# Second attention's projection: six of eight query tiles turned by a transposing DMA, key work shared out anew between ScalarE and VectorE

## The chip, the cores and the metric

The kernel runs on the 8 NeuronCores of one Trainium2 chip as one launch, every core with the same program. Two cores share one of the four batch elements; both compute its two attentions in full and each gives back half of the rows. No core waits for another. The time is the device time of one execution in microseconds, which is that of the slowest core; lower is better. Engines are named PE (TensorE), ACT (ScalarE), DVE (VectorE), POOL (GpSimd) and SP (SyncE, which here only issues DMAs).

## The reference, cut to what matters

One hybrid layer: four residual blocks, each behind a layernorm. The change lies in the third, attention B, in the part that makes queries and keys out of the normalized input `x` of 1024 tokens by 128:

```python
q = (xn @ Wq).reshape(b, n, h, dh).transpose(0, 2, 1, 3)      # h = 16 heads, dh = 64
kv = x @ Wkv
...
q = _l2norm(q) * q_scale
k = _l2norm(k) * k_scale
sim = jnp.einsum('bhid,bhjd->bhij', q, k) * SCALE
...
attn = jax.nn.softmax(sim, axis=-1)
out = jnp.einsum('bhij,bhjd->bhid', attn, v)
```

So each query and key row of 64 numbers per head is scaled to length one before the scores. The kernel holds queries and keys as two fp16 numbers each, a high part and what is left over (the low part), so that scores keep fp32-like accuracy.

## The kernel before, in words

The program runs in this order: attention A, a feed-forward block, attention B, a second feed-forward block. Attention B does its 16 heads in two halves of 8 (`hf` 0 and 1); each half is a projection, `project_b`, followed by the attention proper, `attend_b`. All engines have their order written out by hand, and semaphores (`s[...]`, those of the half) hold an instruction until what it needs is there. In the profile the projection of half 0 lies at 288 to 333 us and that of half 1 at 437 to 475 us.

`project_b` goes over 8 tiles of 128 tokens (`NT` = 8). For tile i:

- PE multiplies the tile with the weights of queries, keys and values (L1374, `project_tile`) into PSUM.
- ACT squares queries and keys (L1482), DVE sums the squares (L1560), ACT takes the root (L1498), DVE the reciprocal (L1568) and scales queries and keys (L1544, into `qn` and `kn`, both in `tb_full`). A third L1544 on DVE writes the high part of the keys in fp16 (`kp`, in `tb_lo`).
- POOL scales the queries per element (L1528, into `qc`), ACT makes their high part (L1495, `qp`, in `tb_hi`), and POOL the low parts of keys (L1516) and queries (L1521). The buffers `qp` and `kp` hold two tiles.
- PE turns the tile: eight 128x128 transposes (one a head, high and low part side by side) of the queries and eight of the keys, L1440, into `psS0` and `psS1`. The turned queries are copied to `tb_qa` by ACT (L1463); the turned keys to `tb_ka` by ACT for tiles 0, 2 and 4 (L1463) and by DVE for tiles 1, 3, 5, 6 and 7 (L1550).
- ACT and DVE also copy and split the values (L1473, L1554).

For every pair of tiles SP then issues copies from SBUF to SBUF of 256 KB each, on one queue: the high parts of the queries to `tb_qb` (L1421, called qb below), of the keys to `tb_kc` (L1426, kc), the low parts of the keys to `tb_kb` (L1427, kb), and the high parts of the keys once more into the lower half of `tb_ka` (L1414). Pairs are numbered 0 to 3; the last pair's qb and kc are made by ACT and DVE instead. PE's maxima of the scores (`max_scores_b`, L1312 to L1314) for query tiles 2 and 3 need qb and kc of pairs 0 and 1, those for query tile 4 need qb and kc of pair 2. They stand in PE's order after the turns; everything of the half follows behind them.

Of the kernel before, what the change touches and what calls it, by code (L numbers as in the profile page):

```python
# [18 lines left out]
ALU = mybir.AluOpType  # L19
# [4 lines left out]
P = 128  # L24
# [1149 lines left out]
def use(n, k):  # L1174
# [15 lines left out]
B_SEMS = ("rows_q rows rows0 rows1 rows2 rows_last proj q_sq k_sq summed rooted rn "  # L1190
          "q_normed k_normed q_scaled q_hi k_hi v_hi q_lo k_lo v_lo qa_turned ka_turned qa_done "
          "ka_done k_lo_moved k_hi_doubled m_loaded use_ready use_done s_ready exp_done null_sub null_exp null_parts "
# [185 lines left out]
def project_b(nc, block, t, d, hf):  # L1378
# [10 lines left out]
    qn, kn, qc = (t["full"][:, 2 * i:2 * i + 2, :].rearrange("p i (h e) -> p i h e", e=DB) for i in range(3))  # L1389
    qp = t["hi"][:, 0:4, :].rearrange("p a b -> p (a b)").rearrange("p (i h s e) -> p i h s e", i=2, s=2, e=DB)  # L1390
    kp = t["lo"][:, 0:4, :].rearrange("p a b -> p (a b)").rearrange("p (i h s e) -> p i h s e", i=2, s=2, e=DB)
# [6 lines left out]
    def _(sp):  # L1398
# [11 lines left out]
        def double(i):  # L1410
# [3 lines left out]
            sp.dma_start(t["ka"][DB:P, :, cols], t["ka"][0:DB, :, cols]).then_inc(s["k_hi_doubled"], 16)  # L1414

        for i in range(NT // 2):

            cols = slice(i * 2 * P, (i + 1) * 2 * P)
            if i < NT // 2 - 1:
                sp.wait_ge(s["qa_done"], 2 * i + 2)  # L1420
                sp.dma_start(t["qb"][0:DB, :, cols], t["qa"][0:DB, :, cols]).then_inc(s[f"rows{i}"], 16)  # L1421
            if i > 0:
                double(i - 1)
            sp.wait_ge(s["ka_done"], 2 * i + 2)
            if i < NT // 2 - 1:
                sp.dma_start(t["kc"][0:DB, :, cols], t["ka"][0:DB, :, cols]).then_inc(s[f"rows{i}"], 16)  # L1426
            sp.dma_start(t["kb"][0:DB, :, cols], t["ka"][DB:P, :, cols]).then_inc(s["k_lo_moved"], 16)  # L1427
        double(NT // 2 - 1)

    @block.tensor  # L1430
    def _(pe):
        m = nc.tensor
        def turn(k, j):

            pe.wait_ge(s[("q_lo", "k_lo")[j]], k + 1)
            if k > 0:
                pe.wait_ge(s[("qa_done", "ka_done")[j]], k)
            for n in range(HALF):
                src = (qp, kp)[j][:, k % 2, n, :, :].rearrange("p s e -> p (s e)")
                ins = m.transpose(psX[j][:, n, :], src, t["identh"][:])  # L1440
            ins.then_inc(s[("qa_turned", "ka_turned")[j]], 1)
# [16 lines left out]
    def _(act):  # L1458
        a = nc.scalar
        def take_turned(k, j):  # L1460
            n = ("qa", "ka")[j]
            act.wait_ge(s[n + "_turned"], k + 1)
            a.activation(t[n][:, :, k * P:(k + 1) * P], psX[j][:], ACT.Copy).then_inc(s[n + "_done"], 1)  # L1463

        def copy_query_rows(k):

            act.wait_ge(s["qa_done"], k + 1)
            cols = slice(k * P, (k + 1) * P)
            a.activation(t["qb"][0:DB, :, cols], t["qa"][0:DB, :, cols], ACT.Copy).then_inc(s["rows_q"], 1)
# [5 lines left out]
        for i in range(NT + 2):  # L1475
            if i < NT:
                for j, name in enumerate(("q_sq", "k_sq")):
# [4 lines left out]
                    a.activation(sq[:, i % 2, j], ps[j][i % 2][:], ACT.Square).then_inc(s[name], 1)  # L1482
            if 3 <= i <= NT and i % 2:
                take_turned(i - 3, 1)
            if 0 < i < NT:
                take_values(i)
            if 1 <= i <= NT:
                k = i - 1

                if k == NT - 1:  # L1490
                    take_turned(k - 1, 0)
                act.wait_ge(s["q_scaled"], k + 1)
                if k >= 2:
                    act.wait_ge(s["qa_turned"], k - 1)
                a.activation(qp[:, k % 2, :, 0, :], qc[:, k % 2], ACT.Copy).then_inc(s["q_hi"], 1)  # L1495
            if i < NT:
                act.wait_ge(s["summed"], i * 2 + 2)
                a.activation(root[:, i % 2], ss[:, i % 2], ACT.Sqrt).then_inc(s["rooted"], 1)  # L1498
            if i == 0:
                take_values(i)  # L1500
            if i >= 2 and i != NT:
                take_turned(i - 2, 0)
# [4 lines left out]
    def _(pool):  # L1507
# [3 lines left out]
        for i in range(NT + 1):  # L1511
            if i >= 1:
# [5 lines left out]
                if k == NT - 1:  # L1518
                    break
                pool.wait_ge(s["q_hi"], k + 1)  # L1520
                g.tensor_tensor(qp[:, k % 2, :, 1, :], qc[:, k % 2], qp[:, k % 2, :, 0, :], ALU.subtract)\  # L1521
                 .then_inc(s["q_lo"], 1)
# [9 lines left out]
    def _(dve):  # L1532
# [24 lines left out]
        for i in range(NT):  # L1557
# [5 lines left out]
            if i > 0:  # L1563
                split_values(i)
            if i >= 4 and i % 2 == 0:
                take_turned(i - 3)
            dve.wait_ge(s["rooted"], i + 1)
            v.reciprocal(rn[:, i % 2], root[:, i % 2]).then_inc(s["rn"], 1)  # L1568
            dve.wait_ge(s["rn"], i + 1)
            for j, (to, name) in enumerate(((qn, "q_normed"), (kn, "k_normed"))):  # L1570
# [24 lines left out]
def attend_b(nc, block, t, hf, last_out):  # L1595
# [30 lines left out]
    def _(pe):  # L1626
# [80 lines left out]
        for (h, k), n in zip(first, OUT_STEPS):  # L1707
# [502 lines left out]
```

## Time and profile before

| | |
|---|---|
| median of 3 runs | 629.62 us (628.93 to 630.44) |
| profiled execution | 629.45 us |
| its span on the slowest core (core 7) | 627.6 us |
| other cores | 621.7 to 626.4 us |
| busy share of the span | PE 84%, DVE 74%, ACT 67%, POOL 47% |
| the two projections of attention B, up to the first L1312 of query tile 4 | 288.5 to 332.75 and 437 to 474.75 us |

The busy shares are means over stages with different limits. Within the projections no engine computes all the time, and the rows below are taken from there: timelines by engine (start, duration, engine, line, operation, and in brackets how long the engine had idled and what released it), and the DMA views, which give sizes, packets and the time from an issue to the landing of its data. Times in rows are counted from the start of the span.

### The profile page before, as it was taken

Reading aid. Unit: us, or ns where it says so; the run is one execution under the profiler, and the core shown is the slowest. Engines: PE = TensorE matmul, PEld = TensorE weight load, DVE = VectorE, ACT = ScalarE, POOL = GpSimd, SP = SyncE. Lnnn points to the kernel's source line nnn. Section 1 sums busy time; section 2 is a strip of 40 time slices with the busy share of each in tenths; the row PEclk is TensorE's granted clock in tenths of the full one; section 3 lists DMA queues with packets and bytes.
Section 4 is the critical chain, followed back from the end, with each engine's and each line's share of the span. In section 5 each row is a group of like instructions: output and inputs, shape, how many; then the busy total and the mean of one; then the engine's idle time right before and its main releaser. Section 6 shows DMA issues by size and latency. Waiting matters only on the chain. (4 is left out here: it accounts for less than half of the span.)

```text
span 627.6 us, 15741 instructions; the slowest of 8 cores (621.7 to 627.6 us)
## 1 busy us (share of the span) xinstructions
PE 528.8 (84%) x6254; PEld 325.5 (52%) x6254; DVE 465.9 (74%) x845; ACT 419.0 (67%) x823; POOL 294.0 (47%) x381
## 2 busy tenths in 40 slices
PE   3258998998899878787778999998869899999965
PEld 2102232333233333553345888986437888989844
DVE  4597889998999014675986789886985389997375
ACT  2502788797888862445782798998784388889641
POOL 4120444555455531522870565654780165655163
PEclk9755799999999998697995899999996899999998
DMA  4485101000000009203254000001165000000610
GB/s 116 151 144 145 65 7 37 3 1 3 2 3 7 2 1 332 71 2 65 55 111 95 2 3 3 4 5 42 38 116 102 3 2 4 2 5 2 194 76 18
DMA packets 28282, 32.02 MB, mean 51 GB/s; under 512 B 6317, under 2 KB 23863, under 8 KB 27455
## 3 DMA queue, kind: packets, MB, share of 16 engines
q1 hardware_dynamic: 28209, 31.01, 19.9%
q8 instruction: 51, 0.84, 0.6%
q14 instruction: 22, 0.18, 0.1%
HBM read 21.63 MB, written 1.84 MB: 37 GB/s over the span
## 5 line engine op out<-in xcount | busy, mean ns | idle before, releaser
L912 ACT ACTIVATE aa_prob<-aa_psS 128x512 f32<-128x512 f32 x256 | 139.6, 596 | 55.9 <-PE aa_psS L1027 54.1
L930 DVE TENSOR_REDUCE aa_mx<-aa_psM 128x2 f32<-128x1024 f32 x128 | 148.4, 1218 | 16.3 <-PE aa_psM L1034 15.5
L1817 POOL TENSOR_TENSOR tb_lo<-tb_full,tb_hi 128x512 f16<-128x512 f32 x64 | 73.9, 1157 | 78.1 <-ACT tb_full L1762 77.5
L1762 ACT ACTIVATE tb_hi<-b_psS 128x512 f16<-128x512 f32 x144 | 87.9, 610 | 29.0 <-PE b_psS L1652 23.6
L1337 DVE TENSOR_REDUCE tb_nm<-b_psM 128x1 f32<-128x512 f32 (+7 forms) x128 | 91.8, 751 | 14.8 <-PE b_psM L1314 13.7
L1034 PE MATMUL aa_psM<-aa_k,aa_q 48*128 48x512 bf16 x256 | 77.4, 432 | 23.7 <-DVE aa_mx L930 12.2
L1651 PE MATMUL b_psS<-tb_qa,tb_ka 128*128 128x128 f16 x576 | 89.1, 222 | 2.7 <-ACT tb_full L1762 0.6
L870 POOL TENSOR_TENSOR aa_prob<-aa_prob,aa_near 128x256 f32<-128x256 f32 x64 | 46.7, 730 | 93.4 <-ACT aa_prob L912 93.3
L1652 PE MATMUL b_psS<-tb_qb,tb_kb 94*128 94x128 f16 x576 | 88.8, 222 | 0.0
L1762 ACT ACTIVATE tb_full<-b_psS 128x512 f32<-128x512 f32 x144 | 88.0, 611 | 0.0
L1027 PE MATMUL aa_psS<-aa_q,aa_k 51*128 51x512 bf16 x256 | 81.6, 397 | 4.2 <-DMA aa_q<-aa_mT 4.2
L1838 DVE TENSOR_TENSOR tb_lo<-tb_full,tb_hi 128x512 f16<-128x512 f32 x80 | 55.9, 700 | 17.6 <-ACT tb_full L1762 17.2
L1686 PE MATMUL b_psO<-tb_v,tb_hi 128*128 128x65 f16 x576 | 66.5, 194 | 0.9 <-POOL tb_lo L1817 0.9
L1688 PE MATMUL b_psO<-tb_v,tb_lo 128*128 128x65 f16 x576 | 66.7, 194 | 0.0
L1687 PE MATMUL b_psO<-tb_v,tb_hi 128*128 128x64 f16 x576 | 66.4, 192 | 0.0
L1312 PE MATMUL b_psM<-tb_kc,tb_qb 91*128 91x512 f16 x192 | 54.3, 359 | 5.2 <-DVE tb_nm L1337 2.6
L1651 PEld LDWEIGHTS b_psS<-tb_qa,tb_ka 128*128 128x128 f16 x576 | 55.5, 99 | 5.6 <-ACT tb_full L1762 3.8
L1652 PEld LDWEIGHTS b_psS<-tb_qb,tb_kb 94*128 94x128 f16 x576 | 56.9, 99 | 0.0
L1686 PEld LDWEIGHTS b_psO<-tb_v,tb_hi 128*128 128x128 f16 x576 | 54.2, 98 | 4.5 <-ACT tb_full L1762 1.0
L1687 PEld LDWEIGHTS b_psO<-tb_v,tb_hi 128*128 128x128 f16 x576 | 53.0, 98 | 0.8 <-issue 0.3
L1688 PEld LDWEIGHTS b_psO<-tb_v,tb_lo 128*128 128x128 f16 x576 | 53.0, 97 | 0.0
L1091 PE MATMUL aa_psO<-aa_prob,aa_vst 128*32 128x256 f32 (+1 forms) x576 | 42.2, 376 | 1.3 <-ACT aa_oT L901 1.3
(253 smaller groups left out, 1072.1 us busy)
## 6 DMA issues: line engine op xcount, KB each, us to landing
tw<-in_tw_dram SPq DMA_DIRECT2D x2, 2048.0 KB, 12.5
perm<-in_perm_dram SPq DMA_DIRECT2D x1, 2048.0 KB, 11.7
tb_kb<-tb_ka SPq DMA_DIRECT2D x8, 256.0 KB, 4.7
tb_ka<-tb_ka SPq DMA_DIRECT2D x8, 256.0 KB, 4.2
tb_qa<-in_tw_dram SPq DMA_DIRECT2D x1, 2048.0 KB, 9.6
tb_ka<-in_tw_dram SPq DMA_DIRECT2D x1, 2048.0 KB, 17.1
parts<-pa_parts SPq DMA_DIRECT2D x6, 256.0 KB, 2.4
tb_qb<-tb_qa SPq DMA_DIRECT2D x6, 256.0 KB, 3.5
```

What stands on the lines that cost most here:

```text
L912: nc.scalar.activation(prob[:, kb % 4, h, half * 512:half * 512 + 512], psS[(at * 4 + 2 * half + h) % 3][:], ACT.Exp).then_inc(exp_done, 1)
L930: v.tensor_reduce(mx[:, tile % 2, :, tile // 2], psM[which][:].rearrange("p (h q) -> p h q", h=2), AX.X, ALU.max, negate=True).then_inc(us ...
L1027: mm.matmul(psS[at % 3][:], head(k, rows[h], i * 2 + h, kb * P, (kb + 1) * P), head(q, rows[h], i * 2 + h, half * 512, half * 512 + 512), ...
L1034: return mm.matmul(psM[which][:, h * 512:h * 512 + 512], head(q, qk_rows[h], p * 2 + h, qb * P, (qb + 1) * P), head(k, qk_rows[h], p * 2 + ...
L1337: ins = v.tensor_reduce(nm[:, q:q + 1], M[:, col:col + (q + 1) * P], AX.X, ALU.max, negate=True)
L1651: m.matmul(out, row("ka", P, n, *keys), row("qa", P, n, *queries), start=True, stop=False)
L1652: ins = m.matmul(out, row("kb", B_ROWS, n, *keys), row("qb", B_ROWS, n, *queries), start=False, stop=(q != kb))
L1686: m.matmul(out, hi[:, r, cols], v1, start=False, stop=False, skip_group_check=True)
L1687: m.matmul(out[:, 0:DB], hi[:, r, cols], v2, start=False, stop=False, skip_group_check=True)
L1688: ins = m.matmul(out, lo[:, r, cols], v1, start=False, stop=(q == kb), skip_group_check=True)
L1762: a.activation(to[:, r, :], psS[(par + u) % 2][:], ACT.Exp).then_inc(s["exp_done"], 1)
L1817: p.tensor_tensor(lo[:, r, :], full[:, r, :], hi[:, r, :], ALU.subtract).then_inc(s["lo_pool"], 1)
```

## The change

The queries of tiles 0 to 5 (`BY_DMA` = 6) are no longer turned by PE and copied by ACT. SP issues a transposing DMA for each, straight from `tb_hi` to `tb_qa`. Each of these waits for the low part of its tile (`q_lo`) and for the landing of the one before it (`qa_moved`, 16 a landing). `qp` now holds three tiles instead of two, and the high part of tile k waits for the landing of transpose k-3. Tiles 6 and 7 go by PE and ACT as before. Further, ACT copies the turned keys of tiles 0 to 5 (before: 0, 2 and 4), and makes the high part of the keys of odd tiles out of `kn` (before: DVE for all tiles, out of PSUM).

```diff
+BY_DMA = 6
...
-    qp = t["hi"][:, 0:4, :].rearrange("p a b -> p (a b)").rearrange("p (i h s e) -> p i h s e", i=2, s=2, e=DB)
+    q_flat = t["hi"][:].rearrange("p a b -> p (a b)")
+    qp = q_flat.rearrange("p (i h s e) -> p i h s e", i=3, s=2, e=DB)
+    q_rows = q_flat.rearrange("p (i w) -> p i w", i=3)
...
+        def turn(k):
+
+            if k > 0:
+                sp.wait_ge(s["qa_moved"], 16 * k)
+            sp.wait_ge(s["q_lo"], k + 1)
+            sp.dma_start_transpose(t["qa"][:, :, k * P:(k + 1) * P], q_rows[:, k % 3, :]).then_inc(s["qa_moved"], 16)
+
+        turn(0)
+        turn(1)
         for i in range(NT // 2):
 
             cols = slice(i * 2 * P, (i + 1) * 2 * P)
+            if 2 * i + 2 < BY_DMA:
+                turn(2 * i + 2)
             if i < NT // 2 - 1:
-                sp.wait_ge(s["qa_done"], 2 * i + 2)
+                sp.wait_ge(s["qa_moved"], 16 * (2 * i + 2))
                 sp.dma_start(t["qb"][0:DB, :, cols], t["qa"][0:DB, :, cols]).then_inc(s[f"rows{i}"], 16)
...
             sp.dma_start(t["kb"][0:DB, :, cols], t["ka"][DB:P, :, cols]).then_inc(s["k_lo_moved"], 16)
+            if 2 * i + 3 < BY_DMA:
+                turn(2 * i + 3)
         double(NT // 2 - 1)
...
+            if j == 0 and k < BY_DMA:
+                return
             pe.wait_ge(s[("q_lo", "k_lo")[j]], k + 1)
...
-            if 3 <= i <= NT and i % 2:
+            if 3 <= i <= NT:
                 take_turned(i - 3, 1)
...
+                if k % 2:
+                    act.wait_ge(s["k_normed"], k + 1)
+                    if k >= 2:
+                        act.wait_ge(s["ka_turned"], k - 1)
+                    a.activation(kp[:, k % 2, :, 0, :], kn[:, k % 2], ACT.Copy).then_inc(s["k_hi"], 1)
                 act.wait_ge(s["q_scaled"], k + 1)
-                if k >= 2:
-                    act.wait_ge(s["qa_turned"], k - 1)
-                a.activation(qp[:, k % 2, :, 0, :], qc[:, k % 2], ACT.Copy).then_inc(s["q_hi"], 1)
+                if k >= 3:
+
+                    act.wait_ge(s["qa_moved"], 16 * (k - 2))
+                a.activation(qp[:, k % 3, :, 0, :], qc[:, k % 2], ACT.Copy).then_inc(s["q_hi"], 1)
...
-            if i >= 4 and i % 2 == 0:
-                take_turned(i - 3)
...
-            scaled_rows(kp[:, i % 2, :, 0, :], i, 1, "k_hi")
+            if i % 2 == 0:
+                dve.wait_ge(s["k_normed"], i + 1)
+                if i >= 2:
+                    dve.wait_ge(s["ka_turned"], i - 1)
+                scaled_rows(kp[:, i % 2, :, 0, :], i, 1, "k_hi")
...
-        take_turned(NT - 3)
         take_turned(NT - 2)
```

SP's queue from the first pair's copies on, before (qb, kc, kb of pair 0; qb and the doubling of keys, then kc and kb of pair 1):

```order
L1421 DMA tb_qb<-tb_qa 64x8x256
L1426 DMA tb_kc<-tb_ka 64x8x256
L1427 DMA tb_kb<-tb_ka 64x8x256
L1421 DMA tb_qb<-tb_qa 64x8x256
L1414 DMA tb_ka<-tb_ka 64x8x256
L1426 DMA tb_kc<-tb_ka 64x8x256
L1427 DMA tb_kb<-tb_ka 64x8x256
```

The same stretch of SP's queue after the change:

```order
L1424 DMA_TRANSPOSE tb_qa<-tb_hi 128x8x128 x3
L1435 DMA tb_qb<-tb_qa 64x8x256
L1440 DMA tb_kc<-tb_ka 64x8x256
L1441 DMA tb_kb<-tb_ka 64x8x256
L1424 DMA_TRANSPOSE tb_qa<-tb_hi 128x8x128 x2
L1435 DMA tb_qb<-tb_qa 64x8x256
L1417 DMA tb_ka<-tb_ka 64x8x256
L1440 DMA tb_kc<-tb_ka 64x8x256
L1441 DMA tb_kb<-tb_ka 64x8x256
L1424 DMA_TRANSPOSE tb_qa<-tb_hi 128x8x128
```

Transposes 0 to 2 stand ahead of the first pair's three copies, 3 and 4 behind them, and 5 behind the four copies of the second round; pair 2's qb and kc follow behind transpose 5.

DVE's work for tiles 4 and 5, before (L1560 sums squares, L1554 splits values, L1550 copies turned keys, L1544 to `tb_lo` is the keys' high part):

```order
L1560 TENSOR_REDUCE tb_ss<-tb_sq 128x8 x2
L1554 TENSOR_TENSOR tb_v<-b_psO,tb_v 128x512
L1550 COPY tb_ka<-b_psS 128x8x128
L1568 RECIPROCAL tb_rn<-tb_root 128x16
L1544 SCALAR_TENSOR_TENSOR tb_full<-tb_rn,b_psM 128x512 x2
L1544 SCALAR_TENSOR_TENSOR tb_lo<-tb_rn,b_psM 128x8x64
L1560 TENSOR_REDUCE tb_ss<-tb_sq 128x8 x2
L1554 TENSOR_TENSOR tb_v<-b_psO,tb_v 128x512
L1568 RECIPROCAL tb_rn<-tb_root 128x16
L1544 SCALAR_TENSOR_TENSOR tb_full<-tb_rn,b_psM 128x512 x2
L1544 SCALAR_TENSOR_TENSOR tb_lo<-tb_rn,b_psM 128x8x64
```

DVE's work for the same two tiles after the change:

```order
L1585 TENSOR_REDUCE tb_ss<-tb_sq 128x8 x2
L1579 TENSOR_TENSOR tb_v<-b_psO,tb_v 128x512
L1591 RECIPROCAL tb_rn<-tb_root 128x16
L1569 SCALAR_TENSOR_TENSOR tb_full<-tb_rn,b_psM 128x512 x2
L1569 SCALAR_TENSOR_TENSOR tb_lo<-tb_rn,b_psM 128x8x64
L1585 TENSOR_REDUCE tb_ss<-tb_sq 128x8 x2
L1579 TENSOR_TENSOR tb_v<-b_psO,tb_v 128x512
L1591 RECIPROCAL tb_rn<-tb_root 128x16
L1569 SCALAR_TENSOR_TENSOR tb_full<-tb_rn,b_psM 128x512 x2
```

The copy of turned keys and the odd tile's high part are gone from DVE; both stand in ACT's order now, where the copies of turned queries of tiles 0 to 5 are gone.

## Rows read from the trace of the kernel before

**Rows 1.** Timeline of PE, half 0: first L1312 of query tile 4, first scores.

```profile
332.75 0.69 PE L1312 MATMUL b_psM<-tb_kc,tb_qb 91*128 91x512 f16 x2 [1.33 <-DMA tb_kc<-tb_ka]
...
344.70 0.31 PE L1651 MATMUL b_psS<-tb_qa,tb_ka 128*128 128x128 f16 x1
```

**Rows 2.** Timeline of PE, half 1: first L1312 of query tile 4.

```profile
474.75 0.69 PE L1312 MATMUL b_psM<-tb_kc,tb_qb 91*128 91x512 f16 x2 [0.87 <-DMA tb_kc<-tb_ka]
```

**Rows 3.** Windows, half 1: stretch, length, busy us (count) of PE, PEld, DVE, ACT, POOL; PEclk, DMA share, GB/s.

```profile
474.70:496.00 21.30, 21.08 (x242) 18.89 (x243) 5.66 (x13) 7.87 (x15) 1.16 (x6) 0.73 0.21 41
```

**Rows 4.** Timeline of SP's queue, half 0: copies of pair 2, the last doubling.

```profile
325.95 0.59 SPq L1421 DMA_DIRECT2D tb_qb<-tb_qa  x1
326.58 0.62 SPq L1414 DMA_DIRECT2D tb_ka<-tb_ka  x1
327.96 0.59 SPq L1426 DMA_DIRECT2D tb_kc<-tb_ka  x1
328.60 1.36 SPq L1427 DMA_DIRECT2D tb_kb<-tb_ka  x1
...
339.85 0.59 SPq L1414 DMA_DIRECT2D tb_ka<-tb_ka  x1
```

**Rows 5.** DMA issues at 325 to 330 us: KB each, us from issue to landing.

```profile
tb_qb<-tb_qa SPq DMA_DIRECT2D x1, 256.0 KB, 3.4
tb_ka<-tb_ka SPq DMA_DIRECT2D x1, 256.0 KB, 4.2
tb_kc<-tb_ka SPq DMA_DIRECT2D x1, 256.0 KB, 4.7
...
tb_kb<-tb_ka SPq DMA_DIRECT2D x1, 256.0 KB, 5.4
```

**Rows 6.** Timeline of SP's queue, half 1, and landing of that copy: pair 2's kc.

```profile
470.00 0.59 SPq L1426 DMA_DIRECT2D tb_kc<-tb_ka  x1
...
tb_kc<-tb_ka SPq DMA_DIRECT2D x1, 256.0 KB, 4.6
```

**Rows 7.** L1421 alone, the instructions of that line, all six copies: us to landing.

```profile
DMA to landing us min/median/max: 3.4/3.5/3.6
```

**Rows 8.** DMA queue at 327.5:333, then at 20:24: packets, MB, share of 16 engines.

```profile
q1 hardware_dynamic: 1986, 0.99, 98.6%
...
q1 hardware_dynamic: 747, 1.34, 88.5%
```

**Rows 9.** Timeline of POOL: queries' low part of tiles 0, 1; both halves.

```profile
297.21 1.16 POOL L1521 TENSOR_TENSOR tb_hi<-tb_full,tb_hi 128x512 f16<-128x512 f32 x1
...
301.79 1.15 POOL L1521 TENSOR_TENSOR tb_hi<-tb_full,tb_hi 128x512 f16<-128x512 f32 x1
...
440.84 1.15 POOL L1521 TENSOR_TENSOR tb_hi<-tb_full,tb_hi 128x512 f16<-128x512 f32 x1 [1.55 <-ACT tb_hi L1495]
...
444.38 1.15 POOL L1521 TENSOR_TENSOR tb_hi<-tb_full,tb_hi 128x512 f16<-128x512 f32 x1
```

**Rows 10.** Timeline of DVE, half 1, tiles 4 and 5, and the next pair's start.

```profile
452.86 0.68 DVE L1550 COPY tb_ka<-b_psS 128x1024 f16<-128x1024 f16 x1
...
455.06 0.69 DVE L1544 SCALAR_TENSOR_TENSOR tb_lo<-tb_rn,b_psM 128x512 f16<-128x512 f32 x1
...
457.29 0.69 DVE L1554 TENSOR_TENSOR tb_v<-b_psO,tb_v 128x512 f16<-128x512 f32 x1 [0.35 <-ACT tb_v L1473]
...
461.90 0.68 DVE L1550 COPY tb_ka<-b_psS 128x1024 f16<-128x1024 f16 x1
```

**Rows 11.** Timeline of PE and of ACT, half 1: a turn held by DVE's copy; a query copy.

```profile
453.69 0.61 PE L1440 MATMUL b_psS<-wb_identh,tb_lo 128*128 128x128 f16 x8 [2.38 <-DVE tb_ka L1550]
...
452.50 1.01 ACT L1463 ACTIVATE tb_qa<-b_psS 128x1024 f16<-128x1024 f16 x1
```

**Rows 12.** Groups by line at 288.5:344.7, POOL: count, busy us, mean ns, idle before.

```profile
L1528 POOL TENSOR_TENSOR tb_full<-tb_full,c 128x512 f32<-128x512 f32 x8 | 10.1, 1268 | 9.0 <-DVE tb_full L1544 9.0
L1516 POOL TENSOR_TENSOR tb_lo<-tb_full,tb_lo 128x512 f16<-128x512 f32 x8 | 9.2, 1156 | 0.4
```

More of the change, by code:

```diff
@@ L1190 @@
 B_SEMS = ("rows_q rows rows0 rows1 rows2 rows_last proj q_sq k_sq summed rooted rn "
-          "q_normed k_normed q_scaled q_hi k_hi v_hi q_lo k_lo v_lo qa_turned ka_turned qa_done "
+          "q_normed k_normed q_scaled q_hi k_hi v_hi q_lo k_lo v_lo qa_turned ka_turned qa_done qa_moved "
           "ka_done k_lo_moved k_hi_doubled m_loaded use_ready use_done s_ready exp_done null_sub null_exp null_parts "
@@ L1433, in turn @@
         def turn(k, j):
+            if j == 0 and k < BY_DMA:
+                return
             pe.wait_ge(s[("q_lo", "k_lo")[j]], k + 1)
-            if k > 0:
-                pe.wait_ge(s[("qa_done", "ka_done")[j]], k)
+            before = k - (1 - j) * BY_DMA
+            if before > 0:
+                pe.wait_ge(s[("qa_done", "ka_done")[j]], before)
             for n in range(HALF):
-                src = (qp, kp)[j][:, k % 2, n, :, :].rearrange("p s e -> p (s e)")
+                src = (qp[:, k % 3], kp[:, k % 2])[j][:, n, :, :].rearrange("p s e -> p (s e)")
                 ins = m.transpose(psX[j][:, n, :], src, t["identh"][:])
@@ L1461, in take_turned @@
             n = ("qa", "ka")[j]
-            act.wait_ge(s[n + "_turned"], k + 1)
+            act.wait_ge(s[n + "_turned"], k + 1 - (1 - j) * BY_DMA)
             a.activation(t[n][:, :, k * P:(k + 1) * P], psX[j][:], ACT.Copy).then_inc(s[n + "_done"], 1)
         def copy_query_rows(k):
-            act.wait_ge(s["qa_done"], k + 1)
+            act.wait_ge(s["qa_done"], k + 1 - BY_DMA)
             cols = slice(k * P, (k + 1) * P)
@@ L1500, in _ @@
                 take_values(i)
-            if i >= 2 and i != NT:
+            if i > NT:
                 take_turned(i - 2, 0)
@@ L1520, in _ @@
                 pool.wait_ge(s["q_hi"], k + 1)
-                g.tensor_tensor(qp[:, k % 2, :, 1, :], qc[:, k % 2], qp[:, k % 2, :, 0, :], ALU.subtract)\
+                g.tensor_tensor(qp[:, k % 3, :, 1, :], qc[:, k % 2], qp[:, k % 3, :, 0, :], ALU.subtract)\
                  .then_inc(s["q_lo"], 1)
@@ L1576, in _ @@
                 scaled_rows(to[:, i % 2], i, j, name)
-            dve.wait_ge(s["k_normed"], i + 1)
-            if i >= 2:
-                dve.wait_ge(s["ka_turned"], i - 1)
-            scaled_rows(kp[:, i % 2, :, 0, :], i, 1, "k_hi")
+            if i % 2 == 0:
[3 more added lines that the diff above has]
+                scaled_rows(kp[:, i % 2, :, 0, :], i, 1, "k_hi")
             if i == 0:
                 split_values(i)
-        take_turned(NT - 3)
         take_turned(NT - 2)
         dve.wait_ge(s["q_hi"], NT)
-        v.tensor_tensor(qp[:, 1, :, 1, :], qc[:, 1], qp[:, 1, :, 0, :], ALU.subtract).then_inc(s["q_lo"], 1)
+        v.tensor_tensor(qp[:, (NT - 1) % 3, :, 1, :], qc[:, 1], qp[:, (NT - 1) % 3, :, 0, :], ALU.subtract).then_inc(s["q_lo"], 1)
         copy_key_rows(NT - 2)
@@ L1633, in scores @@
             if n == u == 0:
-                pe.wait_ge(s["qa_done"], NT)
+                pe.wait_ge(s["qa_done"], NT - BY_DMA)
+                pe.wait_ge(s["qa_moved"], 16 * BY_DMA)
                 pe.wait_ge(s["k_lo_moved"], 16 * NT // 2)
@@ L1712, in _ @@
                 if n and step == 0:
-                    pe.wait_ge(s["qa_done"], NT)
+                    pe.wait_ge(s["qa_done"], NT - BY_DMA)
                     pe.wait_ge(s["ka_done"], NT)
```

## The prediction

> **What bounds the kernel now.** The change touches only the two projections of attention B, so I looked for what each of them hands on last. The timeline of PE shows it: the maxima of query tile 4 begin at 332.75 us in half 0 and 474.75 us in half 1, both times after idling (1.33 and 0.87 us) for a DMA into `tb_kc` [rows 1, 2]. That DMA is the kc of pair 2. It was issued at 327.96 and landed 4.7 us later, at 332.66; in half 1 at 470.00 plus 4.6, 474.6 [rows 4 to 6]. So **the landing of pair 2's kc is the end of each projection**. What follows is passed on whole: in half 1 PE is busy for 21.08 of the next 21.3 us [rows 3]; in half 0 PE goes through the maxima to the first scores at 344.70, and the other thing these need, the last doubling of keys, is issued at 339.85 [rows 1, 4], lands within 4.2 us [rows 5] and hangs on the same queue behind kb, so it moves along with kc.
>
> What sets kc's issue now is computing. For tiles 4 and 5 of half 1, DVE goes from one copy of turned keys to the next in 461.90 - 452.86 = 9.04 us with only 0.35 us of waiting [rows 10], and PE's turn of the keys waits 2.38 us for that copy [rows 11].
>
> **The change part by part.**
>
> *DVE and ACT.* DVE loses four high parts of keys at 0.69 us and three copies of turned keys at 0.68 us per half [rows 10]: 4 x 0.69 + 3 x 0.68 = 4.8 us. ACT loses six copies of queries and gains three of keys of the same shape (1.01 us each [rows 11]) and four high parts (bounded by DVE's 0.69): -6.1 + 3.0 + 2.8 = -0.3 us, nothing. The pair that took 9.04 us would take 9.04 - 0.68 - 0.69 - 0.35 = 7.3 us on DVE. POOL, whose work is unchanged, needs 1.27 + 1.16 + 1.15 = 3.58 us a tile, 7.2 a pair [rows 9, 12], so it is next but doesn't yet stop DVE. If nothing else were late, each half would gain at most about **4.8 us**. The six turns taken off PE (0.61 us each [rows 11]) save nothing: PE waits there.
>
> *The transposes.* In exchange six DMAs stand in SP's queue, each waiting for the one before it to land, and pair 2's qb waits for all six. Behind a waiting SP stand the copies of every pair. So I walk that chain from issue to landing, with three prices.
>
> A copy of 256 KB alone lands 3.5 us after its issue [rows 7]. When the queue is full, 1986 packets take 5.5 us x 16 engines x 98.6%, which is 43.7 ns for a packet of 498 bytes [rows 8]; 512 packets on 16 engines are **1.4 us of service**, so 2.1 us of the 3.5 are fixed. Copies issued close together are served one after another: the four of rows 5 were issued at 325.95, 326.58, 327.96 and 328.60 [rows 4] and landed at 329.35, 330.78, 332.66 and 334.0, 1.3 to 1.9 us apart.
>
> The trace of before has no transposing DMA, so its service w must be bounded. Lower end: it moves as many bytes as a copy, 1.4 us. Upper end: its output falls into short runs. One head's 128 tokens are 256 bytes in a row of `tb_qa`, so 256 KB are 1024 runs. The price of a packet falls slowly with size: packets of mostly 2 KB (1.34 MB in 747, mean 1794 bytes) cost 4 us x 16 x 88.5% / 747 = 75.8 ns [rows 8]; with 43.7 ns at 498 bytes that is 0.0248 ns a byte, hence 37.7 ns at 256 bytes and w = 1024 x 37.7 / 16 = **2.4 us**. If the pieces were 128 bytes, 34.5 ns x 2048 / 16 = 4.4 us. I take 2.4, from the run length that the code shows, and keep 1.0 (cheaper than a copy, which no row excludes) and 4.4 for the range.
>
> The chain, from the issue of transpose 1 to the landing of pair 2's kc, 0.07 us (an estimate) for each hand-over by semaphore:
> - transposes 1 and 2, each alone: 2 x (2.1 + w) + 0.07;
> - transpose 3 is issued when 2 has landed, but behind qb, kc and kb of pair 0, which SP issued right behind 2: 3 x 1.4 + w;
> - transpose 4 alone: 2.1 + w + 0.07;
> - transpose 5 behind qb, the doubling, kc and kb of the second round: 4 x 1.4 + w;
> - then qb, the doubling and kc of pair 2: 0.07 + 2.1 + 3 x 1.4.
>
> Sum: **22.6 + 5w**. Transpose 1 is issued when tile 1's low part is ready (301.79 + 1.15 = 302.9 in half 0, 444.38 + 1.15 = 445.5 in half 1) and transpose 0, issued at 298.4 and 442.0, has landed [rows 9]. With w = 2.4 a lone transpose takes 4.5 us, so transpose 1 goes at 303.0 and at 446.65. With 22.6 + 12.05 = 34.65 the kc lands at 337.65 instead of 332.66 (**+5.0**) and at 481.3 instead of 474.6 (**+6.7**).
>
> *The other added wait.* ACT makes the high part of tile k only when transpose k-3 has landed, and ACT's squares and roots of later tiles stand behind that. With w = 2.4 transposes 2, 3 and 4 land at about 312, 319 and 323 us, about when ACT gets to tiles 5, 6 and 7 at the faster pace. I cost it at nothing; DVE and POOL then run dry, but what waits last is SP's chain anyway.
>
> Sum against the profiled execution: 629.45 + 11.7 = **641 us**. The median of the runs, 629.62, is 0.2 above that execution.
>
> *Weighed against the notes.* The row says 1.4 us of service for a plain copy of these bytes [rows 7, 8]. The Trainium skill, page "Advanced Engine Details and Errata", section "X-Bar Transpose (TRN2)", says a transposing DMA on this chip is as fast as a regular one; by that the sum would be the 630 us of the second rival. No run here shows it yet. The skill's page "VectorE: DVE Perf Modes", section "The three transpose paths", speaks against the change: a 128x128 transpose takes 390 ns on TensorE and 1309 ns by DMA. Here PE does eight in 0.61 us [rows 11], well below that page's figure for TensorE. If its DMA figure held for each of the eight blocks in turn, w would be an estimated 10.5 us and the sum 22.6 + 52.5 = 75 us a half, about 738 us in all.
>
> **The rivals.**
>
> *Faster: the chain keeps ahead of DVE.* Per half the kc lands 22.6 + 5w after transpose 1's issue (303.0 and 445.6 for a small w). Both halves together break even at 748.6 + 45.2 + 10w = 332.66 + 474.6, so w = **1.34 us** decides it. With w = 1.0 the kc lands at 330.6 and 473.2: 626.0 us. The other way there is that transposes don't queue behind the copies: at a lone 3.5 us each the chain is 5 x 3.57 + 6.3 = 24.2 us, the kc lands at 327.2 and 469.8, DVE's 4.8 us are got back in both halves, and the time is about **620 us**. For it: a lone copy lands in 3.5 us, under the 3.65 us a tile that DVE would then take. Against it: the four landings 1.3 to 1.9 us apart, and that w = 1.34 is below the price of a plain copy.
>
> *No change.* At w = 1.4, a plain copy's price, the kc lands at 302.9 + 0.1 + 29.6 = 332.6 and 475.2: 0 and +0.6, **630 us**. For it: the bytes are the same. Against it: the runs are half as long.
>
> *Much slower: the DMA writes short pieces.* At 128 bytes, w = 4.4 and a lone transpose takes 6.5 us; transpose 1 goes at 305.0 and 448.6, the chain is 44.6, the kc lands at 349.6 and 493.2, +17 and +18.6: **665 us**; with shorter pieces it grows without bound. Then ACT stalls at tile 6 too, but in the shadow of the chain. For it: the source rows lie across partitions, so the DMA must take them apart somewhere. Against it: nothing in the trace. That SP is held longer by such an issue than the 0.6 us of a copy [rows 4] would act the same way.
>
> That the change doesn't do what it says is hardly open: the order of SP's queue has six transposes per half.
>
> **How the numbers follow.** A difference of 0.2%, 1.3 us, is about what measurements of this kernel can tell from none. I give the forecast (w from 1.8 to 3.5, 634 to 655 us) 0.52, the faster rival 0.24, no change 0.09, the much slower one 0.15. So faster is 0.24, same 0.09, slower 0.52 + 0.15 = 0.67. The range must leave out no more than 2 in 10: 621 leaves out only the best end of the faster rival, 664 the dear part of the slow one. The forecast's own range is 634 to 655.
>
> **What would show it.** In the profile after: (1) transposes alone (0 to 2) land 4 to 5 us after their issue, 3 and 5 after more, since copies lie ahead; 3.5 us for all of them is the faster rival, over 6 the slow one. (2) SP waits before each of L1424, and pair 2's kc is issued 4 to 7 us later than before, counted from the first query low part. (3) PE's first L1312 of query tile 4 waits for `tb_kc` far longer than 1.3 us, with DVE idle too. (4) DVE's pair of tiles 4 and 5 takes 7.3 to 7.6 us. The prediction is wrong if (1) fails, or if the maxima of tile 4 no longer wait for a DMA.

## The result, and the profile after

The changed kernel took 634.83 us (median of 5 runs, 632.68 to 653.87) against 629.08 us for the kernel before beside it (5 runs, 628.59 to 630.44): ratio 1.0083, 95% interval 1.0054 to 1.0112. So it is slower, by 5 to 6 us where 11.7 were forecast. A run in which the cores of one die show a lower granted clock and a longer span, as that of 653.87 us, counts in the medians and not in the ratios. The profiled run took 634.83 us with a span of 633.0 us on its slowest core, core 1; the rows below are that core's.

The timeline of PE, at the first L1313 (L1312 before) of query tile 4 in half 0 and half 1, and of DVE in the same places, answers to [rows 1, 2]:

```profile
332.76 0.69 PE L1313 MATMUL b_psM<-tb_kc,tb_qb 91*128 91x512 f16 x2 [5.64 <-DMA tb_kc<-tb_ka]
...
480.13 0.69 PE L1313 MATMUL b_psM<-tb_kc,tb_qb 91*128 91x512 f16 x2 [8.14 <-DMA tb_kc<-tb_ka]
...
333.59 1.70 DVE L1338 TENSOR_REDUCE tb_nm<-b_psM 128x1 f32<-128x640 f32 x2 [5.93 <-PE b_psM L1315]
...
480.97 1.70 DVE L1338 TENSOR_REDUCE tb_nm<-b_psM 128x1 f32<-128x640 f32 x2 [8.43 <-PE b_psM L1315]
```

PE waits 5.64 and 8.14 us for pair 2's kc where it waited 1.33 and 0.87, and DVE is idle beside it, for 5.93 and 8.43 us: no computing holds PE up, the copy is late. The stamps of half 0 look equal to before (332.76 and 332.75), but the cores don't start the projection at one time. So from here on each half is measured from the start of POOL's first low part of its queries [rows 9] to this row of PE, as a mean over the eight cores: before 35.25 and 34.18 us, now 37.01 and 36.62. That is +1.8 and +2.4 us, **4.2 of the 5 to 6 us**. From the first scores of half 0 to half 1 it took 88.97 us before and 89.90 now, another 0.9; half 1's first stretch differs by 0.85 us, with 5 cores of 8 at 8.51 us instead of 6.81 where 1 core was before. In these cores PE's granted clock falls to 0.50, the lower of its two levels, in a part of that stretch; in the others it stays at 1.00. The windows of core 1 just before and in it (busy us and count of PE, PEld, DVE, ACT, POOL; PEclk; DMA share; GB/s):

```profile
434.00:437.00 3.00, 1.14 (x9) 0.56 (x6) 2.75 (x7) 0.86 (x3) 0.03 (x1) 1.00 0.66 164
437.00:440.40 3.40, 3.40 (x5) 1.35 (x4) 2.46 (x4) 1.20 (x2) 2.39 (x2) 0.50 0.54 130
```

On the chip of e11 and e12 below, that stretch is equally long for both kernels on all cores, so these 0.85 us are not put down to the change.

SP's queue, half 0, with the transposes (L1424) among the copies, answers to [rows 4]; columns are start and the time that SP spent on the issue:

```profile
301.49 4.67 SPq L1424 DMA_TRANSPOSE tb_qa<-tb_hi  x2
306.21 0.71 SPq L1435 DMA_DIRECT2D tb_qb<-tb_qa  x1
306.98 0.61 SPq L1440 DMA_DIRECT2D tb_kc<-tb_ka  x1
307.63 1.32 SPq L1441 DMA_DIRECT2D tb_kb<-tb_ka  x1
309.14 6.68 SPq L1424 DMA_TRANSPOSE tb_qa<-tb_hi  x2
315.87 0.60 SPq L1435 DMA_DIRECT2D tb_qb<-tb_qa  x1
316.52 0.77 SPq L1417 DMA_DIRECT2D tb_ka<-tb_ka  x1
317.34 1.13 SPq L1440 DMA_DIRECT2D tb_kc<-tb_ka  x1
318.51 1.41 SPq L1441 DMA_DIRECT2D tb_kb<-tb_ka  x1
320.01 3.06 SPq L1424 DMA_TRANSPOSE tb_qa<-tb_hi  x1
325.81 0.60 SPq L1435 DMA_DIRECT2D tb_qb<-tb_qa  x1
326.46 0.62 SPq L1417 DMA_DIRECT2D tb_ka<-tb_ka  x1
327.12 1.20 SPq L1440 DMA_DIRECT2D tb_kc<-tb_ka  x1
```

Transpose 1 goes at 301.49, transpose 5 at 320.01, and pair 2's qb at 325.81, when transpose 5 has landed, 5.8 us after its issue. Then kc, issued at 327.12, lands after 5.5 us at 332.6. The DMA view of 301.4 to 304.6 us holds transpose 1 and nothing else; below it stand the landing times of all twelve transposes (the instructions of L1424) and of pair 2's copies:

```profile
q1 hardware_dynamic: 1056, 0.26, 41.8%
...
tb_qa<-tb_hi SPq DMA_TRANSPOSE x1, 3.0
...
DMA to landing us min/median/max: 3.0/3.5/7.0
...
tb_qb<-tb_qa SPq DMA_DIRECT2D x1, 256.0 KB, 3.5
tb_ka<-tb_ka SPq DMA_DIRECT2D x1, 256.0 KB, 4.3
tb_kc<-tb_ka SPq DMA_DIRECT2D x1, 256.0 KB, 5.5
```

One transpose is 1056 packets that fill 41.8% of 16 engines for 3.2 us: 3.2 x 16 x 0.418 / 1056 = 20.3 ns for a packet of 256 bytes, and 3.2 x 0.418 = **1.34 us of service**. Alone it lands in 3.0 us, less than a copy's 3.5 [rows 7]. Behind copies its packets take longer, 23 to 42 ns for transposes 3 and 5 over the eight cores; but 28 of these 32 land 0.8 to 1.2 us after the copy ahead of them, and 4 after 2.5 us, so in the queue too most of them cost no more than 1.34 us.

### The profile page after: what moved, and what is told of

Its sections match the earlier page's. It is cut to its first block and busy times, and to the rows that moved or that the text cites. A ratio compares the mean times of both kernels' runs of the same rounds, so it can differ in the third digit from the quotient of the medians.

```text
span 633.0 us, 15546 instructions; the slowest of 8 cores (629.2 to 633.0 us)
## 1 busy us (share of the span) xinstructions
PE 521.8 (82%) x6158; PEld 318.5 (50%) x6158; DVE 458.0 (72%) x831; ACT 418.4 (66%) x825; POOL 292.8 (46%) x381
## 5 line engine op out<-in xcount | busy, mean ns | idle before, releaser
L1034 PE MATMUL aa_psM<-aa_k,aa_q 48*128 48x512 bf16 x256 | 77.7, 433 | 23.6 <-DVE aa_mx L930 12.2
L1313 PE MATMUL b_psM<-tb_kc,tb_qb 91*128 91x512 f16 x192 | 54.5, 360 | 22.5 <-DMA tb_kc<-tb_ka 19.5
## 6 DMA issues: line engine op xcount, KB each, us to landing
perm<-in_perm_dram SPq DMA_DIRECT2D x1, 2048.0 KB, 11.7
```

The source lines that it names most:

```text
L1034: return mm.matmul(psM[which][:, h * 512:h * 512 + 512], head(q, qk_rows[h], p * 2 + h, qb * P, (qb + 1) * P), head(k, qk_rows[h], p * 2 + ...
```

## The experiments

My theory after the result: pair 2's kc still ends each projection, and what it costs is the services and landings that stand ahead of it in SP's queue. Rivals: the new sharing of the keys is what costs; or something that has nothing to do with the queue, such as ScalarE's new wait. The experiments ran on three other chips, on which the kernel before itself took longer (medians 646.49, 646.27 and 645.22 us), about half of it because PE's granted clock in the attention was lower there; the last section shows it. Each kernel's time is compared with the runs of before on its own chip. The stretches of the projections tell more than the totals: of both kernels they agree on two chips within 1.3 us (the first two rows and the last two). "kc" is from POOL's first low part to PE's first matmul on pair 2's kc, "scores" from there to the first scores of half 0, all in us, means of eight cores.

| kernel | transposes a half | kc, half 0 | kc, half 1 | scores | median | ratio to before (95%) |
|---|---|---|---|---|---|---|
| before, first chip | 0 | 35.25 | 34.18 | 11.86 | 629.08 | |
| changed, first chip | 6 | 37.01 | 36.62 | 11.94 | 634.83 | 1.0083 (1.0054 to 1.0112) |
| e1 keys only | 0 | 32.97 | 33.36 | 11.98 | 642.72 | no interval; before 646.49 |
| e2 transposes only | 6 | 38.99 | 38.15 | 11.95 | 653.96 | 1.0150 (1.0035 to 1.0266) |
| e3 transpose 5 ahead | 6 | 37.51 | 36.73 | 11.94 | 650.75 | 1.0106 (0.9937 to 1.0276) |
| e4 reorder | 6 | 31.83 | 31.65 | 15.51 | 643.27 | no interval; before 646.49 |
| e5 keys, kc ahead | 0 | 31.80 | 31.32 | 12.23 | 639.04 | 0.9885 (0.9862 to 0.9908) |
| e6 reorder 2 | 6 | 31.85 | 31.64 | 13.96 | 643.23 | 0.9937 (0.9906 to 0.9967) |
| e7 four by DMA | 4 | 32.96 | 32.74 | 11.94 | 642.82 | 0.9939 (0.9918 to 0.9960) |
| e8 two by DMA | 2 | 32.18 | 31.60 | 11.95 | 640.11 | 0.9899 (0.9876 to 0.9921) |
| e9 two, kc ahead | 2 | 30.39 | 29.79 | 12.35 | 638.92 | no interval; before 645.22 |
| e10 five by DMA | 5 | 34.30 | 33.91 | 11.94 | 644.99 | 1.0047 (0.9970 to 1.0124) |
| e11 before, again | 0 | 36.52 | 33.86 | 11.86 | 644.70 | 0.9966 (0.9881 to 1.0051) |
| e12 changed, again | 6 | 37.37 | 37.10 | 11.95 | 644.88 | 1.0062 (0.9993 to 1.0131) |

### The two parts, one at a time

e1 is the kernel before with the change's work on the keys alone; the first diff is its part on ScalarE. e2 is the changed kernel with the old work on the keys, of which the second diff shows VectorE's part.

```diff
-            if 3 <= i <= NT and i % 2:
+            if 3 <= i <= NT:
                 take_turned(i - 3, 1)
...
+                if k % 2:
...
+                    a.activation(kp[:, k % 2, :, 0, :], kn[:, k % 2], ACT.Copy).then_inc(s["k_hi"], 1)
```

```diff
+            if i >= 4 and i % 2 == 0:
+                take_turned(i - 3)
...
-            if i % 2 == 0:
-                dve.wait_ge(s["k_normed"], i + 1)
...
-                scaled_rows(kp[:, i % 2, :, 0, :], i, 1, "k_hi")
+            dve.wait_ge(s["k_normed"], i + 1)
...
+            scaled_rows(kp[:, i % 2, :, 0, :], i, 1, "k_hi")
...
+        take_turned(NT - 3)
```

> Before, with only the key work shared out anew (ScalarE copies turned keys 0 to 5 and makes odd tiles' high parts); queries still go by PE and ScalarE. Theory (the loss is the DMA queue ahead of pair 2's kc): no loss of the size of the change; ScalarE now carries about 4.2 us a tile (3.5 before plus 0.45 for keys and 0.26 for high parts) against 4.5 us a tile that the pair took, so 627 to 631 us. Rival (the new sharing itself is what costs): 633 us or more, with VectorE waiting for ScalarE's high parts.

> The changed kernel with the old sharing of the key work: only the six transposing DMAs are left of the change. Theory: pair 2's kc still stands behind six transposes and seven copies in one queue, so 634 to 637 us, the changed kernel's time, although VectorE has 4.8 us more work per half. Rival (the sharing costs): back to 629 us.

PE at the first matmul on pair 2's kc, half 0: first e1 (core 4), then e2 (core 0).

```profile
337.01 0.69 PE L1312 MATMUL b_psM<-tb_kc,tb_qb 91*128 91x512 f16 x2 [1.02 <-DMA tb_kc<-tb_ka]
```

```profile
335.44 0.69 PE L1313 MATMUL b_psM<-tb_kc,tb_qb 91*128 91x512 f16 x2 [3.83 <-DMA tb_kc<-tb_ka]
```

The two parts pull in opposite directions. The keys alone bring kc to 33.0 and 33.4 us, 2.3 to 3.6 us earlier than before in half 0 and 0.5 to 0.8 in half 1; the transposes alone make it 39.0 and 38.2, later by 2.5 to 3.7 and by 4.0 to 4.3 (the two ends are the two profiles of before). The first rival falls: the new sharing of the keys pays, and the transposes spend more than it earns. e2 also missed its theory, by which the queue alone sets the time whatever VectorE does: its kc is 1.6 to 2.0 us later than with both parts together in half 0, and 1.0 to 1.5 in half 1. Transpose 3 stands behind pair 0's kc in SP's queue, and with the old work on the keys SP issues that kc 13.7 us after POOL's first low part instead of 11.2 (half 0).

### What in the queue costs

e3 issues transpose 5 right behind transpose 4, so ahead of pair 1's copies:

```diff
             if 2 * i + 2 < BY_DMA:
                 turn(2 * i + 2)
+            if i == 1:
+                turn(5)
...
-            if 2 * i + 3 < BY_DMA:
-                turn(2 * i + 3)
+            if i == 0:
+                turn(3)
```

e4 writes SP's order out and puts the kb copies (`move_low`) and doublings of pairs 0 to 2 behind pair 2's qb and kc (`move_queries`, `move_keys`):

```diff
+        for k in range(3):
+            turn(k)
+        move_queries(0)
+        move_keys(0)
+        turn(3)
+        turn(4)
+        move_queries(1)
+        move_keys(1)
+        turn(5)
+        move_queries(2)
+        move_keys(2)
+        for i in range(3):
+            move_low(i)
+        sp.wait_ge(s["k_lo_moved"], 16 * 3)
...
+        move_low(3)
+        double(3)
```

> The changed kernel with transpose 5 issued right behind transpose 4, ahead of the second round's four copies. Theory: transpose 5 lands about 3 us after its issue instead of 5.8 to 7.0, but the four copies it overtook now stand between it and pair 2's qb and kc; the queue's service ahead of kc is the same, only the idle stretch while SP waits for transpose 5 goes: 1 to 3 us a half, 629 to 633 us. If the chain of landings alone decided (rival), the whole wait of 6 us a half would go: 622 to 624 us.

> The changed kernel with SP's queue in another order: the copies that only the scores need (kb of pairs 0 to 2 and the doublings) behind pair 2's kc; before it stand only transposes and the qb and kc of pairs 0 to 2. Theory (queue ahead of kc): kc lands 6 to 8 us earlier per half, PE's maxima of query tile 4 no longer wait for a DMA but for the last tiles' work, 617 to 622 us, faster than before. Rival (the transposes' own latency, six in a row, decides): no better than 632 us.

e3 left kc where it was, 37.5 and 36.7 us, so its theory (1 to 3 us earlier) and its rival (6) both missed. Pair 1's copies now stand behind transpose 5, and the last of them, kb, lands at 32.3 and 31.5 us instead of 29.1 and 28.8 in e12. Behind it SP no longer waits for a transpose, and kc lands 5.1 us after that kb instead of 8.1 and 8.2: what was gained behind it was lost ahead. e4 took four copies away from ahead of kc, and kc came 5 to 6 us earlier than in e3 and e12, where 6 to 8 were expected; PE still waits for it. In half 0 most of that was then lost again: the first scores come 15.5 us after kc's first matmul instead of 11.9. PE's first scores on core 6, and SP's queue just ahead of them:

```profile
351.97 0.27 PE L1693 MATMUL b_psS<-tb_qa,tb_ka 128*128 128x128 f16 x1 [3.50 <-DMA tb_qb<-tb_turned]
```

```profile
332.26 4.33 SPq L1442 DMA_DIRECT2D tb_kb<-tb_ka  x3
340.56 2.33 SPq L1460 DMA_DIRECT2D tb_ka<-tb_ka  x3
342.94 1.43 SPq L1442 DMA_DIRECT2D tb_kb<-tb_ka  x1
348.42 0.59 SPq L1417 DMA_DIRECT2D tb_ka<-tb_ka  x1
```

The last kb now stands behind a wait for the first three, so the last doubling goes only at 348.42, and the scores wait 3.5 us; the row names the DMA that came last of several. e6 issues all four kb copies first and then the four doublings:

```diff
-        sp.wait_ge(s["k_lo_moved"], 16 * 3)
-        for i in range(3):
+        move_low(3)
+        sp.wait_ge(s["k_lo_moved"], 16 * 4)
+        for i in range(4):
             cols = pair(i)
             sp.dma_start(t["ka"][DB:P, :, cols], t["ka"][0:DB, :, cols]).then_inc(s["k_hi_doubled"], 16)
-        move_low(3)
-        double(3)
```

> The changed kernel, with SP's copies reordered: of every pair only qb and kc are issued between the transposes, and all four kb copies and all four doublings come behind pair 2's kc, the four kb copies first. In the run with the earlier form of this order, half 0's first scores waited 3.5 us for the last doubling, which came late because the last kb copy stood behind a wait for the other three. Theory: pair 2's kc stays at 31.5 to 32.5 us after POOL's first low part in both halves, the first scores of half 0 no longer wait for a doubling by more than 0.5 us, and the time is 3 to 4 us below that earlier order, 0.985 to 0.995 of the kernel before. Rival (what is gained at pair 2's kc is taken back in half 0 by something else, such as the clock or VectorE's work behind it): the time stays within 1.5 us of the earlier order, at 0.993 to 1.000 of the kernel before, with the doublings on time.

```profile
350.97 0.26 PE L1692 MATMUL b_psS<-tb_qa,tb_ka 128*128 128x128 f16 x1 [1.82 <-DMA tb_ka<-tb_ka]
```

That row is core 0's. The wait fell from 3.5 to 1.5 to 2.0 us, not to under 0.5, and with medians of 643.23 against 643.27 us, on two chips on which before differs by 0.2 us, the time was not 3 to 4 us better: my expectation missed. The doublings still hold up the scores, now as the last of eight copies in a row; part of what kc gains is paid by what was pushed behind it. Even so e6, with all six transposes, is 0.6% faster than before (0.3 to 0.9%). Six transposes lose in the order that the change gave the queue, and not in every order.

### How many transposes are paid for

e7, e8 and e10 transpose four, two and five tiles by DMA; the rest goes through PE and ScalarE as before. This is e7; e8 and e10 have 2 and 5 for the 4, and in e10 pair 2's qb waits for both.

```diff
-BY_DMA = 6
+BY_DMA = 4
...
-                sp.wait_ge(s["qa_moved"], 16 * (2 * i + 2))
+                if 2 * i + 2 <= BY_DMA:
+                    sp.wait_ge(s["qa_moved"], 16 * (2 * i + 2))
+                else:
+                    sp.wait_ge(s["qa_done"], 2 * i + 2 - BY_DMA)
...
-            if i > NT:
+            if i - 2 >= BY_DMA and i != NT:
                 take_turned(i - 2, 0)
```

> The changed kernel with four tiles of queries transposed by DMA in place of six; tiles 4 and 5 go through PE and ScalarE as before. Theory (serial services of the transposes between pair 0's and pair 2's copies): pair 2's queue has no transposes 4 and 5 ahead, but kc of pair 1 still comes behind transpose 3; pair 2's kc 34 to 35.5 us after POOL's first low part (33 with none, 37 to 37.5 with six), time 0.995 to 1.004 of the kernel before. Rival (each transpose costs the same wherever it stands): 35.5 to 36.2 us, two thirds of the way from none to six, and 1.003 to 1.010 of the kernel before.

> The changed kernel with only tiles 0 and 1 of the queries transposed by DMA. Theory: both transposes run where the DMA engines carry nothing else and long before the copies that end the projection; pair 2's kc 32.7 to 33.7 us after POOL's first low part, as with the key sharing alone, and a time of 0.990 to 0.999 of the kernel before. Rival (each transpose costs the same wherever it stands): 34.2 to 34.8 us and 0.998 to 1.004.

> The changed kernel with five tiles transposed by DMA; tile 5 goes through PE and ScalarE as before. With four, pair 2's kc came 33.0 and 32.7 us after POOL's first low part, with six 37 us. Theory (each of transposes 4 and 5 is paid in full, being serial with pair 2's copies): 34.5 to 35.5 us and 0.998 to 1.004 of the kernel before. Rival (only the last transpose is paid, since it alone is issued behind pair 1's copies and everything of pair 2 waits for its landing; the fourth and earlier lie under the pace of VectorE and POOL): 32.7 to 33.5 us and 0.992 to 0.998.

By number of transposes, kc comes at 33.0 and 33.4 us (none, e1), 32.2 and 31.6 (two), 33.0 and 32.7 (four), 34.3 and 33.9 (five), 37.0 to 37.4 and 36.6 to 37.1 (six). So **transpose 4 costs 1.2 to 1.3 us and transpose 5 another 2.7 to 3.2**, while four leave kc about where none has it. I had expected four to cost 1 to 2.5 us already and two to cost nothing; two brought kc 0.8 and 1.8 us forward. The first four are not without a price: from two to four, kc loses 0.8 and 1.1 us. With none or two, pair 2's qb goes out when PE and ScalarE have turned its queries (26.1 and 25.9 us with none, 25.3 and 24.7 with two), and the doubling and kc follow it. With four it goes out earlier, at 24.4 and 23.6, and SP then waits for the landing of pair 1's kb, at 27.8 and 27.5. The first four thus save about as much as they cost.

Transpose 4 costs about its service, 1.34 us, or what SP spends on its issue, 1.2 to 1.8 us; no run tells these apart. Transpose 5 costs more than twice that, and SP's queue shows why. These rows of e10 (core 0) answer to those of the changed kernel above from 318.51 on:

```profile
319.81 1.54 SPq L1445 DMA_DIRECT2D tb_kb<-tb_ka  x1
321.44 1.51 SPq L1439 DMA_DIRECT2D tb_qb<-tb_qa  x1
325.60 0.59 SPq L1417 DMA_DIRECT2D tb_ka<-tb_ka  x1
326.23 0.64 SPq L1444 DMA_DIRECT2D tb_kc<-tb_ka  x1
```

With five, pair 2's qb goes out right behind pair 1's kb, and SP waits for that kb to land before it issues the doubling, then kc. With six, qb waits for transpose 5, which lands 1.3 and 1.4 us after that kb (means of the two halves). Then the issue of qb, 0.6 us, stands ahead of the doubling, and its data ahead of kc's: kc lands 5.4 us after its issue instead of 4.4. In all that is 2.9 to 3.1 us. e10 rules out both a price per transpose (that would be 0.7 us each) and the last transpose alone; at 34.3 and 33.9 us it lies just below the 34.5 to 35.5 of its theory.

### The order that the key sharing wants

e5 is e1 with a pair's kc issued ahead of the doubling of the pair before; e9 is e8 with the same swap.

```diff
-            if i > 0:
-                double(i - 1)
             sp.wait_ge(s["ka_done"], 2 * i + 2)
             if i < NT // 2 - 1:
                 sp.dma_start(t["kc"][0:DB, :, cols], t["ka"][0:DB, :, cols]).then_inc(s[f"rows{i}"], 16)
+            if i > 0:
+                double(i - 1)
```

> The kernel before with the new sharing of the keys between ScalarE and VectorE and no DMA transposes; in addition SP issues a pair's kc copy ahead of the doubling of the pair before it, where before it came behind. Theory (the end of each projection is the landing of pair 2's kc, and what stands ahead of it on the 16 DMA engines moves it): from POOL's first low part of the queries to PE's first L1312 matmul of tile 4 it took 33.0 us in half 0 and 33.4 us in half 1 with the key sharing alone; one 1.4 us copy less ahead of it gives 31.3 to 32.3 us, and a time of 0.985 to 0.995 of the kernel before. Rival (that stretch is no longer set by the queue but by the keys' own turning on PE, ScalarE and VectorE): 32.8 to 33.5 us as without the swap, and the time of the key sharing alone (0.990 to 1.000).

> The changed kernel with only tiles 0 and 1 transposed by DMA, and with SP issuing a pair's kc copy ahead of the doubling of the pair before it. Each of the two edits took pair 2's kc to 32 us after POOL's first low part by itself (31.8 and 31.3 us for the swap with the key sharing, 32.2 and 31.6 us for two transposes). If they act on different parts of the same chain, both together give 30.5 to 31.3 us and a time of 0.982 to 0.988 of the kernel before. Rival: with the swap PE no longer waited for kc in two of the runs' cores, so VectorE's and PE's own work ends the stretch there: 31.3 to 31.9 us, and 0.986 to 0.992, the time of the swap with the key sharing.

PE's row in half 0 of e5, core 0, and of e9, core 4:

```profile
338.57 0.74 PE L1312 MATMUL b_psM<-tb_kc,tb_qb 91*128 91x512 f16 x2
```

```profile
325.78 0.69 PE L1313 MATMUL b_psM<-tb_kc,tb_qb 91*128 91x512 f16 x2 [0.31 <-DMA tb_kc<-tb_ka]
```

In e5 there is no bracket any more, on any core and in either half: PE comes to pair 2's kc and doesn't wait, so kc no longer ends the projection there. One copy less ahead of it is worth 1.2 and 2.0 us against e1, and the kernel is 1.15% faster than before (0.9 to 1.4%). e9 has the earliest kc of all, 30.4 and 29.8 us, below the 30.5 to 31.3 of its theory; the wait of 0.31 us in its row is the only one on eight cores and in two halves. Its median is 638.92 us against 645.22, and the lowest two of its 7 runs, 629.29 and 630.26 us, lie below all 29 of before beside it (lowest 635.58); the runs gave no interval, so whether it beats e5 stays open. Either beats both kernels; e8, with no change of order, does too, by 1.0% (0.8 to 1.2%).

### Both kernels again

> The kernel before itself, for its stretches on the chip of these runs: by every theory 35.2 and 34.2 us from POOL's first low part to pair 2's kc as in its first profile, and a ratio of 1.00 to itself.

> The changed kernel itself on the chip of these runs: 37.0 and 36.6 us from POOL's first low part to pair 2's kc and 1.005 to 1.011 of the kernel before, if what the first measurement showed does not hang on the chip. If it does (the attention ran at a granted clock of 0.81 on the chips of the earlier experiments and at 1.00 in the first measurement), 1.012 to 1.020.

On one chip, kc came at 36.5 and 33.9 us before and at 37.4 and 37.1 after: +0.9 and +3.2, together 4.1, as 4.2 on the first chip. How it divides between the halves is less sure: in half 0 the kernel before itself took 1.3 us longer in e11 than in its first profile. The interval of the ratio, 0.9993 to 1.0131, agrees with the first measurement's and doesn't exclude equality by itself.

## Why the prediction was right in direction and wrong in size

- **The end of each projection is pair 2's kc: right.** PE's waits for it grew to 5.64 and 8.14 us, and taking copies from ahead of it brought it forward, one copy by 1.2 and 2.0 us (e5), four by 5 to 6 (e4). e3, which only moved a transpose, left it where it was.
- **DVE gives up 4.8 us, ScalarE stays even: right.** What this work on the keys alone gained, 2.3 to 3.6 and 0.5 to 0.8 us (e1), lies below the 4.8 us that was set as the most. DVE's pair of tiles 4 and 5 was to fall from 9.04 [rows 10] to 7.3 us. It now takes 462.80 - 455.52 = 7.28 us between these rows, the sums that open two pairs:

```profile
455.52 1.27 DVE L1585 TENSOR_REDUCE tb_ss<-tb_sq 128x8 f32<-128x512 f32 x2
...
462.80 0.68 DVE L1585 TENSOR_REDUCE tb_ss<-tb_sq 128x8 f32<-128x512 f32 x1
```

- **ScalarE's added wait costs nothing: right.** No idle time of ScalarE ends with a transpose's landing in that trace.
- **The service w = 2.4 us: this is the term that failed.** I priced a packet by its size, from packets of copies: 37.7 ns for 256 bytes. The run length was right (1056 packets each, 12671 more in the profile for twelve), but such a packet takes 20.3 ns, so w = 1.34 us, below a plain copy's 1.4. The rows of before held copies of 498 and 1794 bytes only, and two points on a line for one kind of transfer said nothing of another kind. Sign (1), lone transposes in 4 to 5 us, failed with it: 1 and 2 land in 3.0 to 3.1 on every core (transpose 0 of half 0, in 4.6 on core 1, shared the engines with packets of 16 KB). So did sign (2): from POOL's first low part, pair 2's kc was issued 1.0 and 1.6 us later than before, not 4 to 7 (means of eight cores). Signs (3) and (4) came.
- **The chain 22.6 + 5w: its order was right, its use not.** With w = 1.34 it gives 29.3 us from transpose 1's issue to kc's landing, break-even; measured were 332.6 - 301.49 = 31.1 us and, in half 1, 32.35. A hand-over by semaphore, put at 0.07 us, took SP 0.02 to 0.03. The formula had no term for SP's issues. Behind three or four copies that take SP 0.6 to 1.5 us each to issue, transpose 3 went 1.1 us and transpose 5 1.5 us after the one before had landed (1.0 and 2.5 in half 1). And it charged all five transposes alike; the counts of two to six show that the first four together leave kc about at the 33.0 and 33.4 us that the key sharing alone gives, and that 5, priced like the others, costs twice as much as 4.
- **The sum.** +5.0 and +6.7 us were forecast for kc; it was +1.8 and +2.4 (0.9 and 3.2 the second time). What a w too high by 1.06 us overstated, five times, SP's issuing time gave back in part. The mechanism forecast thus gave 4.2 of the 11.7 us. That the whole loss came out at about half of the forecast is partly luck: the 0.9 us in the attention and the 0.85 us at the lower clock were in no term of the sum.
- **Left open.** The 0.9 us in the attention of half 0 is not explained. It is one wait of PE for the row of maxima of the last head, loaded by a small DMA:

```profile
422.20 0.70 SPq L1759 DMA_DIRECT2D tb_qb<-tb_turned  x1
...
424.94 0.23 PE L1675 MATMUL b_psS<-tb_qa,tb_ka 128*128 128x128 f16 x1 [1.17 <-DMA tb_qb<-tb_turned]
```

From issue to use that is 2.74 us, on core 2; before, on core 1, it was 418.69 - 416.84 = 1.85 us with a wait of 0.27. e3 and e6, which have six transposes and the key sharing, show 2.6 and 2.8 us; e2, with six transposes and the old keys, 1.9.

The Trainium skill's page "Advanced Engine Details and Errata", section "X-Bar Transpose (TRN2)", calls a transposing DMA as fast as a regular one: by service, 1.34 against 1.4 us, this trace agrees. The 630 us that followed from it in the prediction did not come. The 1309 ns for a 128x128 block in the Trainium skill's "VectorE: DVE Perf Modes", section "The three transpose paths", did not hold for blocks in a row: eight landed in 3.0 us.

## What to carry to other kernels

Price a DMA of a new kind by a run of that kind, or keep both ends; a line through the packets of another kind is no price. When work is moved to a queue, count what the issuing engine spends on each issue as well as the transfers, and ask which of the moved items really stand ahead of the one that ends the stage: here four transposes saved about what they cost, and the last two cost more than the key sharing had gained. Test a change's parts apart: this one held a gain, which its other part spent.

## What the runs showed of the hardware that I had not expected

A transposing DMA of 256 KB holds SP for 1.22 us at least, and up to 3.28 us with copies ahead in the queue, against 0.59 to 1.58 us for a plain copy's issue on the same core; alone, its packets of 256 bytes take half as long as a copy's of 498 in a full queue (20.3 and 43.7 ns [rows 8]).

The same program got two clocks in the attention. The windows from 360 to 420 us (busy us and count of PE, PEld, DVE, ACT, POOL; PEclk; DMA share; GB/s), of the changed kernel on the first chip and in e12:

```profile
360.00:420.00 60.00, 59.30 (x1176) 53.99 (x1173) 54.33 (x107) 54.03 (x119) 37.45 (x58) 1.00 0.02 4
```

```profile
360.00:420.00 60.00, 60.00 (x1045) 54.20 (x1042) 50.40 (x95) 48.06 (x104) 33.02 (x50) 0.81 0.01 3
```

At a granted clock of 0.81 PE does 1045 matmuls in 60 us, at 1.00 1176. The kernel before shows the same two counts nearly, 1173 on the first chip and 1041 in e11, so it is no work of the change. Nor is it the chip alone: in e9, on the chip of e11 and e12, cores 0 to 5 ran this window at 1.00 and cores 6 and 7 at 0.81. From the first scores to half 1 the lower clock makes it 96.7 us in place of 89.0 for the kernel before, about half of the some 16 us by which it was slower in e11.
